# Expert weights taken by columns and split in two during the last scans, the expert slots begun at once, and the last batch's chain cut into pieces between them

**Profiler page.** One profiled execution on the slowest core, in us unless ns is written; L12 is line 12 of the kernel. 1 busy time (PEld: TensorE's weight loads), 2 busy tenths in 40 slices (PEclk: granted clock), 3 DMA queues, 4 the chain that ended last, 5 costly groups with the idle time before them and its releaser, 6 DMA issues.

```text
span 965.6 us, 15352 instructions
## 1 busy us (share of the span) xinstructions
PE 801.1 (83%) x4343; PEld 622.5 (64%) x4343; DVE 833.2 (86%) x1464; ACT 481.7 (50%) x911; POOL 682.3 (71%) x597
## 2 busy tenths in 40 slices
PE   5587888888879879789795886699999999998950
PEld 2244546456447546455473575599999999998950
DVE  1499999999899899999999997677777777889887
ACT  2645355635554564473562244355555555444745
POOL 3066646645878888888795887578888887898630
PEclk9677796976885986977955758699999999999985
DMA  1495445344455455554542531355222223353345
GB/s 35 133 301 184 150 134 170 137 153 137 144 156 183 147 174 170 160 167 176 167 155 93 172 128 43 88 153 168 78 78 76 79 81 111 111 149 100 84 140 168
DMA packets 97189, 131.20 MB, mean 136 GB/s; under 512 B 11444, under 2 KB 72596, under 8 KB 97108
## 3 DMA queue, kind: packets, MB, share of 16 engines
q1 hardware_dynamic: 84868, 106.88, 36.2%
q0 software_dynamic: 9216, 19.04, 6.0%
q10 hardware_dynamic: 3024, 4.29, 1.5%
HBM read 102.17 MB, written 28.00 MB: 135 GB/s over the span
## 4 chain that ended last, share of the span: by engine, by line
DVE 26%; PE 25%; issue 22%; POOL 16%; ACT 6%; DMA 3%; POOLq 0%; DVEq 0%; ACTq 0%; SPq 0%
DVE state L1201 8%; POOL y_rows L577 7%; DVE ps_b L1192 7%; PE ps_y L681 6%; PE ps_b L702 3%; POOL y_row L570 3%; PE ps_s L633 3%; PE ps_s L646 3%; DMA y_rows<-y_slot,y_row 2%; POOL x_sorted L513 2%; POOL prod L540 2%; ACT decay L964 1%; DVE stats L1460 1%; PE ps_b L843 1%; PE ps_s L714 1%
## 5 line engine op out<-in xcount | busy, mean ns | idle before, releaser
L540 POOL TENSOR_TENSOR prod<-state,c_all 128x1024 f32<-128x1024 f32 x128 | 315.0, 2461 | 159.2 <-DVE state L1201 148.9
L1201 DVE TENSOR_TENSOR_SCAN state<-decay,ps_b 128x1024 f32<-128x1024 f32 x128 | 291.9, 2281 | 2.9
L681 PE MATMUL ps_y<-ident,prod 128*128 128x128 f32 x1024 | 185.8, 340 | 10.8 <-ACT yz L1005 10.8
L681 PEld LDWEIGHTS ps_y<-ident,prod 128*128 128x128 f32 x1024 | 147.4, 175 | 70.7 <-issue 65.5
L577 POOL DMA_INDIRECT y_rows<-y_slot,y_row x144 | 149.9, 1041 | 50.1 <-DVE y_slot L1455 31.3
L964 ACT ACTIVATE decay<-dt,a_dn 128x1024 f32<-128x1024 f32 x128 | 142.3, 1142 | 62.7 <-DVE state L1201 61.3
L1192 DVE TENSOR_TENSOR ps_b<-dtx,ps_b 128x1024 f32<-128x1024 f32 x128 | 155.9, 1218 | 16.3 <-PE ps_b L702 15.8
L702 PE MATMUL ps_b<-bc_split,pick 64*128 64x512 f32 x256 | 119.1, 553 | 52.7 <-DVE state L1201 48.5
L513 POOL DMA_INDIRECT x_sorted<-x_row,place x128 | 130.0, 1016 | 28.9 <-issue 27.9
L1112 ACT ACTIVATE act<-ps_b 128x341 f32<-128x341 f32 x144 | 65.7, 456 | 147.1 <-PE ps_b L845 146.1
L702 PEld LDWEIGHTS ps_b<-bc_split,pick 64*128 64x128 f32 x256 | 48.5, 236 | 111.6 <-DVE state L1201 70.0
(11 more groups left out here) (175 smaller groups left out, 1274.7 us busy)
## 6 DMA issues: line engine op xcount, KB each, us to landing
c_all<-c_rows SPq DMA_DIRECT2D x128, 512.0 KB, 3.8
x_slot<-x_sorted SPq DMA_DIRECT2D x144, 65.0 KB, 1.8
u_in<-in_L_attn_u_dram SPq DMA_DIRECT2D x8, 512.0 KB, 6.0
u_res<-in_L_attn_u_dram SPq DMA_DIRECT2D x8, 512.0 KB, 5.9
x_rows<-x_row SPq DMA_DIRECT2D x8, 512.0 KB, 3.7
y_two<-y_rows SPq DMA_DIRECT2D x4, 1024.0 KB, 5.6
raw<-y_rows SPq DMA_DIRECT2D x4, 1024.0 KB, 6.9
out_dram<-x SPq DMA_DIRECT2D x8, 512.0 KB
```

Of the source, the lines that this page charges most:

```text
L540: nc.gpsimd.tensor_tensor(prod[:, n % RING, :], state[:, n % RING, :], c_all[:, n % C_RING, :], ALU.mult).then_inc(prod_ready, 1)
L681: ins = nc.tensor.matmul(ps_y[:, j * P:(j + 1) * P], prod[:, n % RING, j * P:(j + 1) * P], ident[:], is_transpose=True, start=n == 0 and j ...
L1201: nc.vector.tensor_tensor_scan(state[:, n % RING, :], decay[:, n % RING, :], ps_b[n % 2][:], 0.0, ALU.mult, ALU.add).then_inc(state_ready, 1)
```

**Starting point.**

| | before |
|---|---|
| time, median of 3 | 961.73 us |
| profiled execution: time, span | 967.33 us, 965.6 us |
| PE busy | 801.1 us (83%) |
| VectorE (DVE) busy | 833.2 us (86%) |
| ScalarE (ACT) busy | 481.7 us (50%) |
| GpSimd (POOL) busy | 682.3 us (71%) |
| mean granted clock of TensorE | 0.828 |

**Reference program.**

```python
def attn(u):                                     # T = 1024, D = 128, N = 16
    x = silu(depthwise_conv3(u @ Win + b_in))
    dt = softplus(x @ Wdt + bdt); Bm = x @ Wb + bb; Cm = x @ Wc + bc
    h[t] = exp(dt * A) * h[t-1] + dt * Bm * x    # per d and n
    y[t] = sum_n h[t] * Cm
    return (y * silu(u @ Wg + bg)) @ Wout + bout
def ffn(x):                                      # 8 experts, H = 341
    logits = x @ Wgate.T; keep the top 2; gate = softmax over the two
    hidden = silu(x @ W1[e].T) * (x @ W2[e].T)
    return sum_e gate[e] * (hidden @ W3[e].T)
x = layernorm(u + attn(u)); out = layernorm(x + ffn(x))
```

**Change tried.** The host hands W1 and W2 over with the contraction on the partitions, all experts side by side, and W3 likewise, so that TensorE turns none of them. ScalarE rounds the six pieces of W1 and W2 in rows 2 to 7 of the last batch; their low parts, written over the loaded weights, follow the last scan, and the low parts of W3 come in slot 0. The low-part waits of the first slot are split by weight. The last batch's chain uses the other PSUM tile, ps_y, and goes in pieces into slots 0 to 48: residual, statistics, a root by VectorE's arithmetic, normalise, transposes, logits, routing, tables. The pads of group 0 move into the last batch's rows, and the scatters of batches 5 to 7 into slots 4 to 75. SBUF tiles of the slots are laid over named tiles of the scans. y_two is a ring of five batches where it was eight.

```diff
+        raw1 = sb("raw1", [P, EH], F32R)
+        raw2 = sb("raw2", [P, EH], F32R)
+        raw3 = sb("raw3", [P, E * HC, D])
...
+        w1 = [room.take("w1_hi", [P, EH], F32R), raw1]
+        w2 = [room.take("w2_hi", [P, EH], F32R), raw2]
+        w3 = room.take("w3", [P, E * HC, 2, P], F32R)
...
+        y_two = sb("y_two", [P, Y_BATCHES, NT, 2, D])
...
+        PIECE = 1024
+        PREPS = [(k, c, min(PIECE, (EH, EH, E * HP)[k] - c)) for k in range(3) for c in range(0, (EH, EH, E * HP)[k], PIECE)]
+        OF_W1, OF_W2 = sum(k < 1 for k, _, _ in PREPS), sum(k < 2 for k, _, _ in PREPS)
+
+        def prep_whole(i):
+            k, c, width = PREPS[i]
+            return raw3[:, c // P:(c + width) // P, :] if k == 2 else (raw1, raw2)[k][:, c:c + width].bitcast(F32)
...
+            k, c, width = PREPS[i]
+            return w3[:, c // P:(c + width) // P, part, :] if k == 2 else (w1, w2)[k][part][:, c:c + width]
...
+            return ps_y if b == LAST else ps_s
...
+        ROUTE6_AT, RANK6_AT = 1, 8
+        STATS7_AT, AGGR7_AT, ROOT7_AT, ROW7_AT = 13, 17, 19, 25
+        TURN7_AT, X1T7_AT, LOGIT7_AT, ROUTE7_AT, RANK7_AT = 30, 32, 33, 34, 43
+        TABLES_AT = 48
+        LATER = ([(4 + i, B - 3, NT + i) for i in range(NT)]
+                 + [(14 + 4 * i // 3, B - 2, i) for i in range(NT)]
+                 + [(25 + 4 * i // 3, B - 2, NT + i) for i in range(NT)]
+                 + [(49 + 4 * i // 3, B - 1, i) for i in range(NT)]
+                 + [(60 + i, None, i) for i in range(E)]
+                 + [(68 + i, B - 1, NT + i) for i in range(NT)])
+        BUMPS = [(2, B - 3, 0), (3, B - 3, 1), (20, B - 2, 0), (25, B - 2, 1), (61, B - 1, 0), (62, B - 1, 1)]
...
                 if s == 0:
-                    sp.wait_ge(prep_lo, len(preps))
+                    sp.wait_ge(bB_ready, B * N)
+                    sp.wait_ge(decay_ready, B * N)
...
+            PADS_AT = (4, 5, 7, 8, 10, 11, 14, 15)
...
+                    if last and n in PADS_AT:
+                        pad(0, PADS_AT.index(n))
 
             rows(body)
 
@@ -551,15 +594,8 @@
                     pool.wait_ge(gate_ready, b + 1)
                 scatter(b, i)
 
-            BEFORE = NT // 2
             for i in range(NT):
                 scatter_from(B - 3, i)
-            for e in range(E):
-                pad(0, e)
-            for i in range(NT, 2 * NT):
-                scatter_from(B - 3, i)
-            for i in range(BEFORE):
-                scatter_from(B - 2, i)
...
+                for at, b, i in LATER:
+                    if at == s:
+                        if b is None:
+                            pad(G - 1, i)
+                        else:
+                            scatter_from(b, i)
...
-            turn_weights(range(0, 2))
...
             pe.wait_ge(logit_ready, B - 1)
+            for n in range(N - LAG, N):
+                add_state(B - 1, n)
+            turn_x(0)
             turn_y(B - 1)
-            turn_weights(stages[2])
             project_out(B - 1)
...
             def hidden_one(s, p, e):
                 wait(pe, xlo_ready, s + 1)
                 wait(pe, silu_ready, s)
+                if s == 0:
+                    pe.wait_ge(state_ready, B * N)
+                    pe.wait_ge(prep_lo, OF_W1)
...
+                    pe.wait_ge(prep_lo, OF_W2)
...
+                    pe.wait_ge(prep_lo, len(PREPS))
...
-            pe.wait_ge(prep_lo, len(preps))
-            pe.wait_ge(rank_drained, B)
-            turn_x(0)
...
+                if s == RANK6_AT:
+                    pe.wait_ge(res_ready, B)
+                    rank_tokens(B - 2)
+                if s == TURN7_AT:
+                    pe.wait_ge(rank_drained, B - 1)
+                    transpose_x1(B - 1)
+                if s == LOGIT7_AT:
+                    route_logits(B - 1)
+                if s == RANK7_AT:
+                    pe.wait_ge(logit_ready, B)
+                    rank_tokens(B - 1)
...
+            def round_weight(i):
+
+                if i == 0:
+                    act.wait_ge(raw_loaded, 16 * 3)
+                    act.wait_ge(drive_ready, (B - 1) * N)
+                    act.wait_ge(bB_ready, (B - 1) * N)
+                if i == OF_W2:
+                    act.wait_ge(state_ready, B * N)
+                    act.wait_ge(c_saved, 16 * B)
+                nc.scalar.copy(prep_part(i, 0), prep_whole(i)).then_inc(prep_hi, 1)
+
+            def late_gate_of(b):
+
+                e = gap[:, b * NT:(b + 1) * NT]
+                wait(act, route_step, b * ROUTE + 12)
+                nc.scalar.activation(e, e, ACT.Tanh, scale=-0.5).then_inc(gap_tanh, 1)
+                wait(act, gap_tanh, b - (B - 2) + 1)
+                nc.scalar.activation(x1_row[b % ROWS][:, :, D + 1], e, ACT.Identity, bias=half_c[:], scale=0.5).then_inc(gate_ready, 1)
...
+                    if last and 2 <= n < 2 + OF_W2:
+                        round_weight(n - 2)
 
             rows(body)
 
-            def round_weights(pieces):
-                for i in pieces:
-                    act.wait_ge(prep_in, i + 1)
-                    width = preps[i][2]
-                    nc.scalar.copy(prep_part(i, 0), prep_shape(i, prep_bank(i)[:, 0:width])).then_inc(prep_hi, 1)
-
-            act.wait_ge(state_ready, B * N)
-            round_weights(stages[0])
+            for i in range(OF_W2, len(PREPS)):
+                round_weight(i)
             evacuate_y(B - 1)
...
+                if s == RANK6_AT:
+                    late_gate_of(B - 2)
+                if s == RANK7_AT:
+                    late_gate_of(B - 1)
+                if 0 <= s - ROW7_AT < NT // 2:
+                    normalise(B - 1, 0, range(2 * (s - ROW7_AT), 2 * (s - ROW7_AT) + 2))
+                if s == X1T7_AT:
+                    evacuate_x1(B - 1)
...
-                    width = preps[i][2]
-                    nc.vector.tensor_tensor(prep_part(i, 1), prep_shape(i, prep_bank(i)[:, 0:width]), prep_part(i, 0).bitcast(F32),
+                    nc.vector.tensor_tensor(prep_part(i, 1), prep_whole(i), prep_part(i, 0).bitcast(F32),
                                             ALU.subtract).then_inc(prep_lo, 1)
 
-            low_weights(stages[0])
-            low_weights(stages[1])
+            low_weights(range(0, OF_W2))
             gate_y(B - 1)
...
+            def late_steps(s):
+
+                if s == 0:
+                    low_weights(range(OF_W2, len(PREPS)))
+                    residual(B - 1)
+                for k in range(2, 16):
+                    if s == ROUTE6_AT + (k - 2) // 2:
+                        route(B - 2, k)
+                for k in range(16, CHOOSE + LOCATE):
+                    if s == RANK6_AT + (k - 15) // 2:
+                        route(B - 2, k)
+                if 0 <= s - STATS7_AT < NT // 2:
+                    statistics(B - 1, range(2 * (s - STATS7_AT), 2 * (s - STATS7_AT) + 2))
+                if 0 <= s - AGGR7_AT < 2:
+                    aggregate(B - 1, range(4 * (s - AGGR7_AT), 4 * (s - AGGR7_AT) + 4))
+                for i in range(ROOT_STEPS + 1):
+                    if s == ROOT7_AT + i // 3:
+                        late_root(i)
+                for k in range(0, 16):
+                    if s == ROUTE7_AT + (k + 1) // 2:
+                        route(B - 1, k)
+                for k in range(16, CHOOSE + LOCATE):
+                    if s == RANK7_AT + (k - 15) // 2:
+                        route(B - 1, k)
+                if 0 <= s - TABLES_AT < 6 and (s - TABLES_AT) % 2 == 0:
+                    tables(G - 1, (s - TABLES_AT) // 2)
...
-                if s < 3:
-
-                    tables(G - 1, s)
                 if not first:
                     low_hidden(s - 1, (r - 1) % 2)
                 if s >= 2:
                     evacuate_y(s - 2)
+                late_steps(s)
...
+def _by_column(np, w):
+
+    e, h, d = w.shape
+    return np.pad(w.reshape(e * h, d).T, ((0, 0), (0, 2)))
```

More of the change, by code:

```diff
@@ L2 @@
 from contextlib import ExitStack
+import math
 import concourse.bass as bass
@@ L25 @@
 ROW_RING = 16
+Y_BATCHES = 5
 NOWHERE = float(1 << 30)
@@ L39, in build @@
     NT = T // P
-    E, H, _ = W1.shape
-    HC = -(-H // P)
+    E = Wgate.shape[0]
+    EH = W1.shape[1]
+    H = (EH - 2) // E
+    HC = W3.shape[1] // E
     HP = HC * P
-    assert E == NT and E * H % 2 == 0
+    assert E == NT and E * H % 2 == 0 and HC == -(-H // P)
     group_of = [0] * (B - 3) + [1] * 3
@@ L138, in build @@
         decay = sb("decay", [P, RING, T])
-        z = [sb(f"z{i}", [P, T]) for i in range(ROWS)]
         state = sb("state", [P, RING, T])
@@ L143, in build @@
         prod = sb("prod", [P, RING, T])
+        z = [sb(f"z{i}", [P, T]) for i in range(ROWS)]
         yz = sb("yz", [P, T])
@@ L189, in sb @@
             return ctx.enter_context(nc.sbuf_tensor(name, shape, dt))
[L191 to L207, removed]
+        class Room:
+            def __init__(self, first, *rest):
```

(156 more changed lines are left out.)

75 lines of the change are left out of this document (21 added, 54 removed).

**Forecast.** The prediction saw no engine bounding the kernel where the change acts, but a serial chain of 54 us before the first slot. A start 39 us sooner less 12 us given back is 27 us, so 934 us, range 921 to 947.

**After the run.** Slower: a run takes 1.5% more time than it did.

The changed kernel takes 978.56 us (median of 4 runs, 973.38 to 985.0) against 962.74 us for the kernel before in 4 runs: ratio 1.0151 with a 95% interval of 1.0108 to 1.0194. It is slower by 1.5%. The profiled executions span 983.3 and 965.6 us, 17.7 us apart.

What follows compares the result with a forecast made beforehand.

Steps and rivals of the forecast that it cites:

- 39 us of earlier start: Before the expert slots: the first slot starts about 39 us sooner, and everything behind it moves with it.
- 12 us of longer slots: In the slots: given back are some 4 us for VectorE, 5 us for GpSimd and 3 us for TensorE.
- The room that was there: Before the first slot: last scan ends at 564.6 us, first slot's matmul starts at 618.65 us, 54 us later.
- From the last scan to the first slot's matmul: 12 to 14 us stay: low parts of W1 and W2, last products, their sum, turn of y, gate, first token tile.
- The pads among the last batch's products: In the last batch: eight pads cost 2 us more, where GpSimd was busy 35.83 of 50 us.
- GpSimd in the slots: Slots 4 to 75: 2.5 us per slot against 2.07; eight y tiles and lighter slots hide most, 5 us charged.
- The prediction's own way to the other side: GpSimd paces slots 4 to 75, hand-overs stall engines, second group waits for scatters: over 40 us back, 966 us; slower 0.04.
- VectorE and TensorE in the slots: First 56 slots: VectorE's some 20 us of small work costs 4 us; TensorE's last transposes and logits cost 3 us.
- The mixing moves with the slots: Behind the first slot: the mixing is placed by slot number, so it moves with the earlier start.

**Why the prediction was wrong.**

It forecast 934 us, faster, as 39 us of earlier start less 12 us of longer slots. Measured were 978.56 us against 962.74. The profiled executions show 12 us of earlier start and 27.4 us of longer slots, so of the 45 us between forecast and trace 27 lie in the start, 15.4 in the slots, and 2.4 ahead of the last batch and in the tail.

**Main cause.** The expert slots begin only 12 us sooner, since 38 us lay between the last scan and the first slot and 23.3 of them are still used, and the slots give back 27.4 us. 16.5 us of that are two stalls in which in-order engines stand behind work of a late GpSimd: ScalarE in slot 20, for a scatter that landed 7.35 us later, and SyncE, which issues no tile load for 10 us before slot 95 because its load of y has to wait for GpSimd's last scatters of the first group. With ScalarE's two waits three and four slots later, the mixing three slots later, and nothing else, the slots fell from 334.0 to 321.6 us and the kernel took 965.09 us (ratio to before 1.0054). With one operation of GpSimd per slot (0.30 us and a gap of 0.17) given to VectorE and no wait moved, its lag at slot 72 fell from 13.0 to 6.5 us, the second stall vanished, and the kernel took 969.1 us (1.0045). With both edits, and the weights' low parts kept away from GpSimd's last product, it took 961.25 us against 964.47 (0.995, interval 0.9903 to 0.9997): the change as a scheme then gains half a per cent by that ratio and a third by the medians, and its interval only just leaves out no gain.

**The room that was there: misread, 16 us.** The prediction put the last scan's end at 564.6 us, 54 us ahead of the first slot. That was the last scan on the chain that ended last, not the last scan: the chain goes over to TensorE there. Four more scans follow, and VectorE's own order of time before the change shows the last one:

```profile
578.37 2.28 DVE L1201 TENSOR_TENSOR_SCAN state<-decay,ps_b 128x1024 f32<-128x1024 f32 x1
580.56 0.15 DVE L1305 CAST place<-place_f 128x16 uint32<-128x16 f32 x1
```

So 38.0 us lay between the last scan and the first slot's matmul, 16 us fewer than were shared out.

**From the last scan to the first slot's matmul: 12 to 14 us forecast, 23.3 measured.** 5.2 us are GpSimd's last product, 7.57 us for 2.36, blocked by VectorE's subtractions with both inputs in SBUF; with those held back until the product was done, it took 2.36 us and slot 0's gated product came 5.6 us sooner; it also came 5.5 us sooner in one execution without that edit, in which GpSimd's product happened to take 2.61 us. The Trainium skill, page "SBUF — State Buffer", section "Who interferes with whom", says that a VectorE instruction with two SBUF inputs contends with a GpSimd instruction that reads SBUF. By that rule the product waits, or VectorE does; the trace agrees, with 7.57 us for 2.36 in one execution, and 8.34 us for VectorE's 6.18 in another.

The other 5.2 us are a step that the prediction's list left out: it named the last products, their sum, the turn of y, the gate and the first tile, but the last batch's output projection also stands ahead of the first slot's matmul in TensorE's order. The tile that it named can be loaded only after the last pad, which stands behind the late product. Kernel after, TensorE:

```profile
599.92 0.48 PE L817 MATMUL ps_s<-ident,x_slot 128*128 128x128 f32 x1 [4.08 <-DMA x_slot<-x_sorted]
600.19 1.91 PE L715 MATMUL ps_y<-ident,yz 128*128 128x128 f32 x8
603.42 0.79 PE L693 MATMUL ps_y<-bout_r,ones_r 64*128 64x512 f32 x1 [1.32 <-DVE yz L1224]
...
608.60 0.63 PE L840 MATMUL ps_b<-w_hi,x_hi 128*128 x1
```

From 603.42 to 608.60 us is the projection, 5.2 us, with the granted clock at 0.52 (600 to 611 us), close to the lower of its two levels (1.2 GHz); from 592 to 600 us TensorE had been busy for 2.05 of 8 us.

**The pads among the last batch's products: the size right by luck.** The prediction charged 2 us, for pads on a GpSimd that is busy 35.83 of 50 us; 2.8 us were measured (73.8 us for 71.0). But VectorE did not wait for GpSimd's results more than before. The pads shifted GpSimd's products in time, and three small VectorE operations on SBUF inputs met them and took 4.9 us for 0.6, one of them 2.02 us for 0.30. That the pads made the shift is read from the trace; no run took them out.

**GpSimd in the slots: the mechanism right, its price wrong.** The prediction counted 2.5 us of GpSimd's work per slot against 2.07 and said that eight y tiles would hide most of it, for 5 us. The tiles did hide it from VectorE: at lags up to 14.5 us it waited once for a y tile there, 0.6 us. But the lag was counted against that one buffer only. Two waits elsewhere look at GpSimd's position itself, and they cost 16.5 us. The prediction's own way to the other side named hand-overs that stall in-order engines, 40 us given back and 966 us, and it gave a slower kernel a chance of 0.04. The kernel is slower, and engines did stall, but otherwise than described there: at the waits for batch 6's scatters and for the first group's y rows, not in the last batch's chain, and GpSimd caught up in between (0.3 us behind at slots 24 and 44). The 27.4 us given back made the kernel slower only because the start came 12 us sooner and not 39.

**VectorE and TensorE in the slots: 7 us forecast, about 9 measured**, from the 9.2 us that the slots kept when the stalls were gone and GpSimd's small operation was on VectorE. That this is the added work is argued from where it lies. The added work came in lumps: slot 50 lost 2 us to four chained operations of 0.6 us, where VectorE idles only 0.46 us in a usual slot.

**The mixing moves with the slots: right.** From slot 143's gated product to the end the kernel took 38.4 us for 37.9.

**What to carry to other kernels.**

The chain that ended last says which instruction was waited for, not which is the last of its kind: before a gap is shared out, look for its first and last instruction in the order of time of their engine. When an engine is given more than a slot lasts, list every wait on that engine's progress (buffers, marks, loads that others issue) with its distance in slots, not just the ring that it fills; an in-order queue with one early wait stops everything placed behind it. Put a wait for a late engine behind what the others need next, and keep VectorE's operations with both inputs in SBUF away from GpSimd's long SBUF operations where either engine is on the critical path: six large ones delayed a product by 5.2 us, and a product stretched a small one from 0.30 to 2.02 us.

**What the runs showed of the hardware.**

- VectorE's `tensor_tensor` with both inputs in SBUF and GpSimd's product of two SBUF tiles don't run side by side: 7.57 us for 2.36 on GpSimd with VectorE at its 6.18 us, or 2.61 us on GpSimd with VectorE at 8.34. VectorE's six instructions in a row kept GpSimd out until the last was done in the first case; in the second GpSimd got in behind the first. With the same code the first came in three profiled executions, the second in one. What decides it stays open.
- A small VectorE operation pays for it too: `rank`, 128x64, took 2.02 us for 0.30 when it began 0.4 us after a product of GpSimd, and ended 0.1 us after it.
- GpSimd's indirect DMA instructions are slowed beside VectorE's six subtractions too: 1.97 us for 1.01 for the pad. I hadn't expected that.
- The time of one program varies, and mostly along with the mean clock that TensorE is granted: the changed kernel's four runs took 985.0, 980.01, 977.1 and 973.38 us at mean clocks of 0.819, 0.823, 0.830 and 0.838. That is no strict rule: with the two ScalarE waits later one run took 972.53 us at 0.838 and another 963.39 us at 0.836. Batch 7's first scan came at 509 to 512 us in four of the profiled executions and at 502 us in three, though no edit acts before it. That is why the experiments were compared by stretch.
